# A Perceiver layer on one core: the order of five engines in the row part, the last steps, the end, and 64 unread products

## The chip, the cores and the metric

The kernel runs on one core of a Trainium2 chip. Five engines work side by side and wait for each other by semaphores: TensorE (PE) multiplies, VectorE (DVE), ScalarE (ACT) and GpSimd (POOL) work on rows, SyncE (SP) issues most of the transfers. The metric is the device time of one execution in microseconds (us), the median of some runs.

## The reference

Inputs are x (64 x 32 x 256, so 2048 rows of 256) and a context of 64 x 257 x 256. Three parts each add to x: attention to the context, a time and a channel mix along the sequences, and experts, of which each row takes two.

```python
# _L0_xattn_ref(q, k, v, ...): 16 heads of 16
attn = jax.nn.softmax(jnp.einsum('bhqd,bhkd->bhqk', qh, kh) * scale, axis=-1)
out = jnp.einsum('bhqk,bhkd->bhqd', attn, vh)
return out @ Wo.T + bo

# _L0_attn_ref(x, ...): along the sequence, C = 256, I = 1024
h = rmsnorm(x, ln1_w)
sh = shift(h)
xk = h * time_mix_k + sh * (1 - time_mix_k)      # xv and xr likewise
k = xk @ W_key
v = xv @ W_value
r = jax.nn.sigmoid(xr @ W_recept)
# wkv_scan, step by step along the sequence:
ekt = jnp.exp(jnp.clip(u + kt, -20.0, 20.0))
out = (a + ekt * vt) / (b + ekt + 1e-08)
ek = jnp.exp(jnp.clip(kt, -20.0, 20.0))
a, b = ew * a + ek * vt, ew * b + ek
x = x + r * wkv @ W_out
h = rmsnorm(x, ln2_w)                            # shift and mix to xk and xr
k2 = jnp.square(jax.nn.relu(xk @ W_key2))
r2 = jax.nn.sigmoid(xr @ W_recept2)
return x + r2 * (k2 @ W_value2)

# _L0_ffn_ref(x, ...): 8 experts, 2 for each row
gate = jax.nn.softmax(flat_x @ w_gate.T, axis=-1)
topk_scores, topk_idx = jax.lax.top_k(gate, TOP_K)
h = jax.nn.gelu(jnp.einsum('td,edh->teh', flat_x, W1) + b1, approximate=False)
y = jnp.einsum('teh,ehd->ted', h, W2) + b2
out = jnp.einsum('ted,te->td', y, cw)            # cw: the two scores, else 0

x = x + _L0_xattn_ref(_layernorm(x), ctx_1024, ctx_1024, ...)
x = x + _L0_attn_ref(_layernorm(x), ...)
x = x + _L0_ffn_ref(_layernorm(x), ...)
```

Shapes, biases' reshaping and the pieces that repeat are left out, and some lines are drawn together.

## The kernel before

All products run in float16, with each float32 factor split into a high and a low half and three passes per product (high by high, high by low, low by high).

The first part, 16 tiles of cross attention in a loop, fills the time up to about 547 us. Then comes the row part: the 2048 rows are 4 chunks of 512, each of 4 tiles of 128 rows. It is a pipeline of steps s = 0 to 5, one after the other in each engine's program. In step s the time mixing of chunk s (tm), the channel mixing of chunk s-1 (cm) and the routing of chunk s-2 (rt) are done, and the front of chunk s+1 (nx) is prepared. The order within a step is written out by hand in the functions named `step`, one for each engine; only semaphores tie the engines together.

The names that matter: key(f), for f = 0 to 7, is TensorE's product for 128 of the 1024 hidden columns (L803, six products of 512 columns). ScalarE takes relu, square and the high half of each (L503, L507, L511), GpSimd subtracts to get the low half (k2_lo_of, L315). The value rows (L901, L940 in step 4) multiply the 1024 hidden columns back, 24 products of 256 columns per tile. The gate rows r2 (L803 with 256 columns) are followed by ScalarE's tanh (L559). rw_high and rw_lo (L515, L315) split the scan's result for wout (L803, 24 products of 256 columns), whose sums VectorE normalizes (time_end, L743 to L751); TensorE transposes the outcome (L820), ScalarE copies it (L593), GpSimd takes the difference of neighbouring rows (difference, L315), and with it VectorE mixes (L762). The scan is wkv_below and wkv_ratio (L700 to L719), once per half of the columns. kvr is key, value and receptance of the next chunk.

Routing of a chunk: ScalarE normalizes its rows (third_norm, L527), TensorE transposes them (L820) and multiplies by the gate (choose, L858), ScalarE takes the scores and their exponent (L519, L533), VectorE makes the softmax and the two choices (gates, L666 to L679), TensorE counts who takes which expert (takers, L866, L867), VectorE works out places (L689 to L695), and GpSimd scatters the rows to memory, four indirect transfers per chunk and choice (scatter, L356).

The experts are 23 tiles of 256 rows (L1272 transposes, L1315 and L1296 products), in the order of experts 7 to 0. Their weights come from memory and are split by GpSimd (split, L331 to L333), expert 7's within the steps 4 and 5. At the end the outputs of the experts are gathered by row for the first and the second choice (L1088). GpSimd weights and adds the first (combine, L1102, L1104), VectorE the second (L1261), and SyncE sends four groups of rows out (L1073).

## Time and profile before

| | us |
|---|---|
| median of 3 runs | 1127.01 (1126.87 to 1127.71) |
| the profiled execution | 1127.51, span 1125.7 |
| PE, DVE, ACT, POOL busy | 947.0, 715.1, 554.6, 742.9 |
| granted TensorE clock, mean | 0.923 |

The span is what the profiler saw between the first and the last instruction; 1.81 us of the execution lie around it. The page divides the span into 40 slices: from the 32nd to the 39th TensorE is busy nine tenths or more (the experts), in the slices 20 to 27, most of the row part, five to nine tenths, and four and two tenths in the 28th and the 30th, which are step 4 with its end and the gap in front of the experts. Busy shares are means over stages with different limits, so the rows below are from the timelines of single steps. A clock of 1.00 is 2.4 GHz.

### The profile page before, as it was taken

Reading aid. Unit: us, or ns where it says so; the run is one execution under the profiler, and the core shown is the slowest. Engines: PE = TensorE matmul, PEld = TensorE weight load, DVE = VectorE, ACT = ScalarE, POOL = GpSimd, SP = SyncE. Lnnn points to the kernel's source line nnn. Section 1 sums busy time; section 2 is a strip of 40 time slices with the busy share of each in tenths; the row PEclk is TensorE's granted clock in tenths of the full one; section 3 lists DMA queues with packets and bytes.
Section 4 is the critical chain, followed back from the end, with each engine's and each line's share of the span. In section 5 each row is a group of like instructions: output and inputs, shape, how many; then the busy total and the mean of one; then the engine's idle time right before and its main releaser. Section 6 shows DMA issues by size and latency. Waiting matters only on the chain.

```text
span 1125.7 us, 27381 instructions
## 1 busy us (share of the span) xinstructions
PE 947.0 (84%) x9069; PEld 720.0 (64%) x9070; DVE 715.1 (64%) x1433; ACT 554.6 (49%) x1186; POOL 742.9 (66%) x1032
## 2 busy tenths in 40 slices
PE   4656899999999999997659797884926999999993
PEld 3334677777777777775334554453625888888883
DVE  5423577777777777777487585886155666753343
ACT  0332466666666666664315465462514455454550
POOL 8489766666666666665227475656848999980495
PEclk9877899999999999999679898987967999999997
DMA  8001133332232222283000000200113554531325
GB/s 302 1 19 53 38 93 91 88 89 79 79 87 81 79 79 79 80 229 90 1 1 1 1 1 1 75 5 33 66 55 115 173 167 138 167 107 56 107 79 168
DMA packets 96410, 91.58 MB, mean 81 GB/s; under 512 B 4592, under 2 KB 89712, under 8 KB 96112
## 3 DMA queue, kind: packets, MB, share of 16 engines
q1 hardware_dynamic: 51824, 46.98, 13.8%
q0 software_dynamic: 7424, 25.17, 6.9%
q10 hardware_dynamic: 37120, 18.88, 6.2%
q8 instruction: 25, 0.41, 0.2%
q14 instruction: 17, 0.14, 0.0%
HBM read 53.79 MB, written 37.22 MB: 81 GB/s over the span
## 4 chain that ended last, share of the span: by engine, by line
PE 65%; DVE 12%; POOL 11%; ACT 5%; issue 5%; DMA 1%; POOLq 0%; DVEq 0%; SPq 0%; ACTq 0%
PE PS L1315 10%; PE PS L1296 9%; PE PS L803 9%; PE PS L1797 6%; PE PS L1826 6%; PE PS L1814 6%; PE PS L1787 5%; PE PS L1841 4%; POOL arena L315 2%; PE PS L901 2%; PE PS L1845 1%; DVE arena L1711 1%; PE PS L820 1%; PE PS L1755 1%; ACT arena L1590 1%
## 5 line engine op out<-in xcount | busy, mean ns | idle before, releaser
L1590 ACT ACTIVATE arena<-PS 128x640 f16<-128x640 f32 x128 | 90.0, 704 | 184.3 <-PE PS L1845 184.3
L803 PE MATMUL PS<-arena 128*128 128x512 f16 (+1 forms) x768 | 151.4, 360 | 16.9 <-POOL arena L315 8.8
L1250 DVE TENSOR_TENSOR arena<-arena 128x1024 f16<-128x1024 f32 x46 | 107.3, 2352 | 89.2 <-ACT arena L1137 89.0
L1692 DVE SCALAR_TENSOR_TENSOR arena<-PS,arena 128x640 f16<-128x640 f32 x128 | 105.4, 824 | 73.3 <-ACT arena L1590 73.3
L803 PEld LDWEIGHTS PS<-arena 128*128 128x128 f16 x768 | 78.7, 103 | 84.1 <-POOL arena L315 9.8
L1315 PE MATMUL PS<-arena 128*128 128x256 f16 x1104 | 126.9, 276 | 1.6 <-DVE arena L1204 1.6
L315 POOL TENSOR_TENSOR arena<-arena 128x512 f16<-128x512 f32 (+1 forms) x64 | 85.4, 1353 | 60.5 <-ACT arena L515 28.9
L1721 DVE TENSOR_REDUCE arena<-PS 128x2 f32<-128x514 f32 x128 | 88.6, 692 | 57.5 <-PE PS L1814 57.5
L1296 PE MATMUL PS<-arena 128*128 x1104 | 124.3, 273 | 0.1
L1315 PEld LDWEIGHTS PS<-arena 128*128 x1104 | 108.9, 99 | 15.5 <-issue 2.0
L1296 PEld LDWEIGHTS PS<-arena 128*128 128x128 f16 x1104 | 107.7, 98 | 13.1 <-issue 0.4
L1797 PE MATMUL PS<-arena 128*128 128x256 f16 x768 | 108.1, 278 | 6.8 <-DVE arena L1679 6.8
L1787 PE MATMUL PS<-arena 128*128 128x257 f16 x768 | 109.6, 279 | 1.4 <-ACT arena L1569 1.4
L1826 PEld LDWEIGHTS PS<-arena 128*128 128x128 f16 x2304 | 77.9, 98 | 47.3 <-issue 46.2
L1615 ACT ACTIVATE arena<-PS,arena 128x257 f32<-128x257 f32 x256 | 106.9, 473 | 1.2 <-DVE arena L1721 1.1
L1814 PE MATMUL PS<-arena 64*128 64x257 f32 x512 | 91.9, 436 | 10.4 <-POOL arena L1479 9.9
L1146 ACT ACTIVATE arena<-PS,arena 128x256 f32<-128x256 f32 x184 | 76.8, 472 | 40.1 <-PE PS L1315 39.3
L1491 POOL TENSOR_SCALAR arena<-arena 128x128 f16<-128x128 f32 x128 | 38.1, 298 | 88.6 <-DVE arena L1702 86.1
L1826 PE MATMUL PS<-arena 128*128 128x65 f16 x2304 | 92.9, 195 | 3.5 <-issue 1.7
L1797 PEld LDWEIGHTS PS<-arena 128*128 128x128 f16 x768 | 74.8, 99 | 22.0 <-DVE arena L1679 11.2
L1787 PEld LDWEIGHTS PS<-arena 128*128 128x128 f16 x768 | 75.1, 100 | 13.1 <-ACT arena L1569 1.8
L1841 PE MATMUL PS<-arena 128*128 128x128 f32 x512 | 82.9, 285 | 0.0
(237 smaller groups left out, 1837.5 us busy)
## 6 DMA issues: line engine op xcount, KB each, us to landing
routed<-arena ACTq DMA_DIRECT2D x16, 1152.0 KB, 6.1
arena<-in_ctx_t SPq DMA_DIRECT2D x64, 257.0 KB, 2.8
arena<-in_w POOLq DMA_DIRECT2D x16, 1024.0 KB, 6.3
returned<-arena SPq DMA_DIRECT2D x1, 5888.0 KB, 27.8
arena<-routed SPq DMA_DIRECT2D x23, 256.0 KB, 2.7
returned<-arena SPq DMA_DIRECT2D x23, 256.0 KB
arena<-in_b SPq DMA_DIRECT2D x23, 128.0 KB, 2.9
arena<-in_w_all SPq DMA_DIRECT2D x1, 2312.0 KB, 12.1
```

The lines of the kernel that those rows point to most:

```text
L315: return g.tensor_tensor(out, a, b, ALU.subtract)
L803: ins = te.matmul(out, lhs(a), rhs(b), start=n == 0, stop=n == last)
L1250: v.tensor_tensor(hid16[:, par, f, LO], gel[:, f], hid16[:, par, f, HI], ALU.subtract).then_inc(g_lo, 1)
L1296: ins = te.matmul(PS[:, 5 + par, D * u:D * (u + 1)], hid16[:, par, f, a, P * u:P * (u + 1)], weights(e, b, W2_AT + (2 * f + b) * D, D), st ...
L1315: ins = te.matmul(PS[:, 1 + f // 2, RT * (f % 2):RT * (f % 2 + 1)], weights(e, a, (2 * k + a) * FF + P * f, P), x16[:, par, k, b], start=m ...
L1615: ins = s.activation(Pr[:, j, h], PS[:, 2 * j + h, 0:SK], ACT.Exp, bias=nm[:, j, h:h + 1])
L1692: v.scalar_tensor_tensor(PT[:, LO], PS[:, 6:8].rearrange("p a n -> p (a n)")[:, 0:5 * P], P_SCALE, PT[:, HI], ALU.mult, ALU.subtract).then ...
L1787: ins = te.matmul(PS[:, 4, 0:SK], W16[:, k, a, WK + P * j:WK + P * (j + 1)], ctx16[:, par, k, b, 0:SK], start=m == 0, stop=m == 5)
L1797: ins = te.matmul(PS[:, 5, 0:D], ctx16[:, par, k, a, P * j:P * (j + 1)], W16[:, k, b, WV:WV + D], start=m == 0, stop=m == 5)
L1814: ins = te.matmul(PS[:, 2 * j + h, 0:SK], Qbd[heads, b // 2, j, b % 2], Kt[heads, b % 2, j, 0:SK], start=True, stop=True)
L1826: ins = te.matmul(PS[:, 2 * (1 - j), OUT0 + 65 * h:OUT0 + 65 * (h + 1)], lhs, rhs, start=m == 0, stop=m == len(terms) - 1)
L1841: te.transpose(PS[:, 6, P * (2 * h + k):P * (2 * h + k + 1)], Pr[:, j, h, P * k:P * (k + 1)], ident)
```

## The change

In the steps 1 to 3 TensorE takes the gate rows of a tile between two keys, the choice after all keys, and two of the four value tiles after wout. ScalarE takes the tanh of the gates and the scores behind the key loop, and rw_high(1) and the exponent ahead of the next front's high half. VectorE does the softmax and the choices right after the scan. GpSimd's scatters move forward by up to a step; of the difference and the third rows' statistic, the latter comes first in step 3.

In step 4 the rows of chunk 2 are normalized, transposed and chosen ahead of the keys; the counts of these are taken between the value products; VectorE splits the weights of expert 7 (split_last, two instructions per matrix), and GpSimd loads those of expert 6 in step 4. At the end of step 4 TensorE multiplies 26, and after the last counts 38 products of 512 columns into a bank that nobody reads afterwards (keep_busy). At the end of the kernel GpSimd issues the second gathers right behind the first; ScalarE weights the first after its last tile, and GpSimd adds.

```diff
         if s < NC:
+            if s == NC - 1:
+                scatter(0, 0)
             if cm:
...
                 first_rs(s + 1)
-            if s >= 3:
-                scatter(s - 3, 0)
             if tm:
                 rw_lo_of(1)
-            if s >= 3:
-                scatter(s - 3, 1)
+            if s == NC - 1:
+                scatter(0, 1)
             if tm:
...
                 euv_of(s + 1, 0)
+            if s == NC - 1:
+                third_rs()
             if tm:
...
                 difference(d2T, h2T).then_inc(d2_t, 1)
-            if cm:
+            if cm and s < NC - 1:
                 third_rs()
+            if s == NC - 1:
+                scatter_tile(1, 0, 0)
+                scatter_tile(1, 0, 1)
         elif s == NC:
-            pool.wait_ge(h2_n, NC)
-            split_w1(NE - 1)
+            scatter_tile(1, 0, 2)
+            scatter_tile(1, 0, 3)
             for f in range(FC):
                 k2_lo_of([f])
-                scatter_tile(1, f // CT, f % CT)
+                if f < CT:
+                    scatter_tile(1, 1, f)
+            pool.wait_ge(w1_ready, 1)
+            load_w1(NE - 2)
+            pool.wait_ge(w2_ready, 1)
+            load_w2(NE - 2)
+            scatter(2, 0)
             third_rs()
-            scatter(2, 0)
             scatter(2, 1)
...
             scatter(NC - 1, 1)
-            pool.wait_ge(back_ready, 1)
-            split_w2(NE - 1)
             pool.wait_ge(routed_sent[NC - 1], 2 * CT * 16)
             pool.sem_inc(chunks_in, 1)
+            pool.wait_ge(back_ready, 1)
...
+        def routed_columns():
+            third_norm()
+            act.wait_ge(x3_ps, r + 1)
+            for k in range(KC):
+                ins = a.activation(x3T[:, k], PS[:, 2 + k], ACT.Copy)
+            ins.then_inc(x3_out, 1)
+
+        def channel_gates():
+            for p in range(2):
+                act.wait_ge(r2_ps, c * 2 + p + 1)
+                a.activation(r2N[:, 2 * p:2 * p + 2], PS[:, 2 + p].rearrange("p (a n) -> p a n", a=2), ACT.Tanh,
+                             scale=0.5 / WS).then_inc(r2_out, 1)
+
+        if s == NC:
+            routed_columns()
         if cm:
...
             gate_out(s, 1)
-        if rt:
-            third_norm()
-            act.wait_ge(x3_ps, r + 1)
-            for k in range(KC):
-                ins = a.activation(x3T[:, k], PS[:, 2 + k], ACT.Copy)
-            ins.then_inc(x3_out, 1)
+        if rt and s != NC:
+            routed_columns()
         if cm:
+            if s == NC:
+                scores_out()
             relu(0)
...
                 square(f - 1)
+                if f == 3 and s == NC:
+                    channel_gates()
                 if f < FC:
...
                 square_hi(f - 1)
-                if f == 3:
-                    for p in range(2):
-                        act.wait_ge(r2_ps, c * 2 + p + 1)
-                        a.activation(r2N[:, 2 * p:2 * p + 2], PS[:, 2 + p].rearrange("p (a n) -> p a n", a=2), ACT.Tanh,
-                                     scale=0.5 / WS).then_inc(r2_out, 1)
+                if f == 1 and s == NC:
+                    exponent()
                 if f == 4 and tm:
                     rw_high(0)
-                if f == 5 and rt:
+            if s < NC:
+                channel_gates()
+                if rt:
                     scores_out()
-                if f == 7 and s == NC:
-                    exponent()
         else:
...
             front_rows(s + 1)
+        if tm and s:
+            rw_high(1)
+        if rt and s < NC:
+            exponent()
+        if nx:
             front_high(s + 1)
...
             first_norm(s)
-        if tm:
+        if s == 0:
             rw_high(1)
-        if rt and s < NC:
-            exponent()
         if tm:
...
+    def split_last(f32, loaded, at_col, form, ready, **sizes):
+        dve.wait_ge(loaded, 16)
+        w = experts[:, NE - 1, at_col:at_col + W2_AT].rearrange(form, a=2, **sizes)
+        own.link(v.tensor_scalar(w[:, :, HI], f32, WS, None, ALU.mult))
+        v.scalar_tensor_tensor(w[:, :, LO], f32, WS, w[:, :, HI], ALU.mult, ALU.subtract).then_inc(ready, 1)
+
     def step(s, tm, cm, rt, nx):
...
             wkv_below(s, 0)
+        if s == NC:
+            places(s - 3)
         if cm:
...
                                            ALU.mult, ALU.add).then_inc(mixed2, 1)
-        if s in (NC - 1, NC):
+        if s == NC - 1:
             places(s - 3)
...
             wkv_ratio(s, 1)
+        if rt:
+            gates_shift(r)
+            gates(r)
+        if s == NC:
+            dve.wait_ge(h2_n, NC)
+            dve.wait_ge(mix2_lo, 4 * NC)
+            split_last(w1f, w1_in, 0, "p (k a f) -> p k a f", w1_ready, k=KC)
+            places(r)
+            split_last(w2f, w2_in, W2_AT, "p (f a d) -> p f a d", w2_ready, f=FC)
+        if s > NC:
+            places(r)
         if nx:
             front_low(s + 1)
-        if rt:
-            gates_shift(r)
-        if s >= NC:
-            gates(r)
-        if s > NC:
-            places(r)
         if tm:
...
             channel_end(s, c)
-        if s == NC:
-            places(r)
-        if rt and s < NC:
-            gates(r)
...
+    def keep_busy(n):
+
+        for _ in range(n):
+            te.matmul(PS[:, 7], W16[:, 0, HI, WK2:WK2 + P], W16[:, 0, HI, WK2:WK2 + 512], start=True, stop=True)
+
     def step(s, tm, cm, rt, nx):
...
             transposed((2, 3), xn3[:, r % 2], x3_ps)
+            if s == NC:
+                choose(r)
+
+        def channel_rows(tiles):
+            rows_out(2, lambda i: [(lambda part, k=k: mix216[:, 1, k, part, P * i:P * (i + 1)], w(k, WR2, D)) for k in range(KC)], r2_ps, tiles)
+
         def key(f):
...
             need(pe, x3_out, s - 1)
-            rows_out(2, lambda i: [(lambda part, k=k: mix216[:, 1, k, part, P * i:P * (i + 1)], w(k, WR2, D)) for k in range(KC)], r2_ps)
-        if rt:
+            if s == NC:
+                channel_rows(range(CT))
+            else:
+                for f in range(3, FC):
+                    key(f)
+                    if f < FC - 1:
+                        channel_rows([f - 3])
+        if rt and s != NC:
             choose(r)
         if cm and s < NC:
-            for f in range(3, FC):
-                key(f)
             value_rows([0, 1])
...
             first_rows(s + 1)
-        if cm and s < NC:
-            value_rows([2])
         if tm:
...
         if cm and s < NC:
-            value_rows([3])
+            value_rows([2, 3])
         if s == NC:
...
                         ins.then_inc(val_ps, 1)
-            takers(r)
+                if f == 2:
+                    takers(r)
+            keep_busy(26)
         if nx:
...
             takers(r)
+            keep_busy(38)
...
         tiles = slice(CT * c, CT * (c + 1))
-        pool.wait_ge(gather_in[n][c], CT * 16)
-        for t in range(CT * c, CT * (c + 1)):
-            k = own.mark(g.tensor_scalar(gathered[:, n, t], gathered[:, n, t], weight[:, n, t:t + 1], 0.0, ALU.mult, ALU.add))
-        pool.wait_ge(pool_step, k)
+        pool.wait_ge(weighted, c + 1)
         g.tensor_tensor(x_all[:, tiles], x_all[:, tiles], gathered[:, n, tiles], ALU.add).then_inc(first_added, 1)
...
     for c in range(NC):
-        combine(0, c)
-    for c in range(NC):
         tiles_stored(c + 1)
         gather(1, c)
+    for c in range(NC):
+        combine(0, c)
...
     expert_tiles(act, step)
+    for c in range(NC):
+        act.wait_ge(gather_in[0][c], CT * 16)
+        for t in range(CT * c, CT * (c + 1)):
+            ins = a.activation(gathered[:, 0, t], gathered[:, 0, t], ACT.Copy, scale=weight[:, 0, t:t + 1])
+        ins.then_inc(weighted, 1)
...
     v = nc.vector
```

TensorE in step 2, behind the transposes of chunk 0's rows (first row): L803 512 are keys or kvr, L803 256 gate rows or wout, L858 the choice, L901 value rows. Before:

```order
L820 MATMUL PS<-arena 128x128 x8
L803 MATMUL PS<-arena 128x512 x18
L803 MATMUL PS<-arena 128x256 x24
L858 MATMUL PS<-arena 128x8 x8
L803 MATMUL PS<-arena 128x512 x30
L901 MATMUL PS<-arena 128x256 x48
L820 MATMUL PS<-arena 128x128 x8
L901 MATMUL PS<-arena 128x256 x24
L803 MATMUL PS<-arena 128x256 x24
L901 MATMUL PS<-arena 128x256 x24
L803 MATMUL PS<-arena 128x512 x24
```

The same place now; L836 answers to L803, L853 to L820, L891 to L858, L945 to L901:

```order
L853 MATMUL PS<-arena 128x128 x8
L836 MATMUL PS<-arena 128x512 x24
L836 MATMUL PS<-arena 128x256 x6
L836 MATMUL PS<-arena 128x512 x6
L836 MATMUL PS<-arena 128x256 x6
L836 MATMUL PS<-arena 128x512 x6
L836 MATMUL PS<-arena 128x256 x6
L836 MATMUL PS<-arena 128x512 x6
L836 MATMUL PS<-arena 128x256 x6
L836 MATMUL PS<-arena 128x512 x6
L891 MATMUL PS<-arena 128x8 x8
L945 MATMUL PS<-arena 128x256 x48
```

The 24 gate rows, one block of four tiles before, now stand in four blocks of 6 between keys; the choice stands behind all keys.

TensorE at the start of the experts: L867 and L870 are the last counts, L1281 and L1282 read the table of tiles, L1272 transposes tile 0. Before:

```order
L867 MATMUL PS<-arena 128x8
L870 MATMUL PS<-arena 128x32
L1281 TENSOR_LOAD arena
L1281 ISA x2
L1282 TENSOR_LOAD arena
L1282 ISA x2
L1272 MATMUL PS<-arena 128x128 x4
```

Now, with L909 the unread products:

```order
L903 MATMUL PS<-arena 128x32
L909 MATMUL PS<-arena 128x512 x38
L1332 TENSOR_LOAD arena
L1332 ISA x2
L1333 TENSOR_LOAD arena
L1333 ISA x2
L1323 MATMUL PS<-arena 128x128 x4
```

The 38 products stand between the last count and the reading of the table, so the engine issues them before it waits for tile 0.

GpSimd at the end of the kernel: L1088 gathers, L1094 waits for stored tiles, L1102 weights, L1104 adds. Before:

```order
L1088 DMA arena<-returned,arena 128x256 x16
L1102 TENSOR_SCALAR arena<-arena 128x256 x4
L1104 TENSOR_TENSOR arena<-arena 128x1024
L1102 TENSOR_SCALAR arena<-arena 128x256 x4
L1104 TENSOR_TENSOR arena<-arena 128x1024
L1102 TENSOR_SCALAR arena<-arena 128x256 x4
L1104 TENSOR_TENSOR arena<-arena 128x1024
L1102 TENSOR_SCALAR arena<-arena 128x256 x4
L1104 TENSOR_TENSOR arena<-arena 128x1024
L1094 TENSOR_LOAD arena
```

Now, from the second group of the second gathers on (L1137 gathers, L1143 waits, L1150 adds):

```order
L1143 TENSOR_LOAD arena
L1143 ISA x2
L1143 TENSOR_LOAD arena
L1143 ISA x2
L1137 DMA arena<-returned,arena 128x256 x4
L1143 TENSOR_LOAD arena
L1143 ISA x2
L1143 TENSOR_LOAD arena
L1143 ISA x2
L1137 DMA arena<-returned,arena 128x256 x4
L1150 TENSOR_TENSOR arena<-arena 128x1024 x4
```

The gathers now stand ahead of the adds, and GpSimd no longer weights.

## Rows read from the trace of the kernel before

**Rows 1.** Timelines of steps 1, 2: start, duration, engine, line, operation, count, [idle <-releaser].

```profile
630.81 0.69 DVE L719 SCALAR_TENSOR_TENSOR arena<-arena 128x512 f32<-128x512 f32 x1
...
658.78 2.74 DVE L762 SCALAR_TENSOR_TENSOR arena<-arena 128x512 f32<-128x512 f32 x4 [4.48 <-POOL arena L315]
...
689.22 1.52 DVE L719 SCALAR_TENSOR_TENSOR arena<-arena 128x512 f32<-128x512 f32 x1
...
693.68 2.07 ACT L457 ACTIVATE arena<-arena 128x256 f32<-128x256 f32 x4 [4.01 <-POOL arena L306]
...
700.72 0.62 ACT L515 ACTIVATE arena<-arena 128x512 f16<-128x512 f32 x1
...
702.62 4.46 PE L803 MATMUL PS<-arena 128*128 128x256 f16 x24 [2.25 <-POOL arena L315]
...
709.53 5.50 PE L803 MATMUL PS<-arena 128*128 128x512 f16 x24
714.87 1.04 PE L820 MATMUL PS<-arena 128*128 128x128 f32 x8
...
721.36 6.65 DVE L762 SCALAR_TENSOR_TENSOR arena<-arena 128x512 f32<-128x512 f32 x4
```

**Rows 2.** Timelines of step 3, by engine.

```profile
752.28 1.53 DVE L719 SCALAR_TENSOR_TENSOR arena<-arena 128x512 f32<-128x512 f32 x1
...
757.22 1.13 POOL L356 DMA_INDIRECT routed<-arena  x1 [0.17 <-issue]
...
764.41 2.78 PE L803 MATMUL PS<-arena 128*128 128x256 f16 x24
...
781.00 3.63 DVE L762 SCALAR_TENSOR_TENSOR arena<-arena 128x512 f32<-128x512 f32 x4
```

**Rows 3.** Timelines of steps 4 and 5, TensorE and ScalarE.

```profile
796.73 1.85 PE L858 MATMUL PS<-arena 128*128 128x8 f32 x16
...
802.07 1.48 PE L940 MATMUL PS<-arena 128*128 128x256 f16 x12 [2.18 <-ACT arena L559]
...
817.67 1.49 PE L940 MATMUL PS<-arena 128*128 128x256 f16 x12 [1.07 <-POOL arena L315]
...
825.86 2.07 ACT L527 ACTIVATE arena<-arena 128x256 f32<-128x256 f32 x4 [10.75 <-POOL arena L389]
...
827.99 1.97 PE L820 MATMUL PS<-arena 128*128 128x128 f32 x8 [7.75 <-ACT arena L527]
831.13 3.58 PE L858 MATMUL PS<-arena 128*128 128x8 f32 x16 [1.18 <-ACT arena L547]
```

**Rows 4.** Timelines of the end, GpSimd and VectorE.

```profile
1076.19 2.80 POOL L1102 TENSOR_SCALAR arena<-arena 128x256 f32<-128x256 f32 x4
...
1094.61 2.35 POOL L1104 TENSOR_TENSOR arena<-arena 128x1024 f32<-128x1024 f32 x1
1097.11 0.99 POOL L1088 DMA_INDIRECT arena<-returned,arena  x1
...
1108.83 3.25 DVE L1261 SCALAR_TENSOR_TENSOR arena<-arena 128x256 f32<-128x256 f32 x8
...
1120.68 1.67 DVE L1261 SCALAR_TENSOR_TENSOR arena<-arena 128x256 f32<-128x256 f32 x4 [1.61 <-DMA arena<-returned,arena]
```

**Rows 5.** Timeline of GpSimd in step 2: the last key splits.

```profile
687.04 4.71 POOL L315 TENSOR_TENSOR arena<-arena 128x512 f16<-128x512 f32 x3 [0.17 <-ACT arena L511]
```

**Rows 6.** Groups of VectorE's instructions, by form: busy us, mean ns, idle before.

```profile
L1639 DVE TENSOR_SCALAR arena<-arena 128x2048 f16<-128x2048 f32 x1 | 1.6, 1559 | 1.9 <-DMA arena<-in_w_all 1.9
L1640 DVE SCALAR_TENSOR_TENSOR arena<-arena 128x2048 f16<-128x2048 f32 x1 | 2.3, 2291 | 0.0
```

**Rows 7.** Windows: us, busy of PE, PEld, DVE, ACT, POOL, then granted clock, DMA.

```profile
831.00:855.00 24.00, 5.52 (x31) 4.81 (x32) 15.70 (x69) 1.10 (x4) 14.08 (x14) 0.50 0.28 89
```

**Rows 8.** Timeline of TensorE at the start of the experts.

```profile
851.88 1.12 PE L1272 MATMUL PS<-arena 128*128 128x128 f32 x4 [11.92 <-DMA arena<-routed]
854.60 5.24 PE L1315 MATMUL PS<-arena 128*128 128x256 f16 x24 [1.60 <-DVE arena L1204]
```

More of the change, by code:

```diff
@@ L1000, in perceiver_layer @@
         assert at["yS"] <= ARENA * 4 - NE * 2 * W2_AT * 2
-        (table_ready, region_filled, chunks_in, b1_in, t_ps, x_hi_out, x_lo_out, hid_ps, gel_out, g_hi, g_lo, y_ps, y_out, back_ready, first_added, added, stored, rows_filled) = [
+        (table_ready, region_filled, chunks_in, b1_in, t_ps, x_hi_out, x_lo_out, hid_ps, gel_out, g_hi, g_lo, y_ps, y_out, back_ready, weighted, first_added, added, stored, rows_filled) = [
             sem(n) for n in ("table_ready region_filled chunks_in b1_in t_ps x_hi_out x_lo_out hid_ps gel_out g_hi g_lo y_ps y_out "
-                             "back_ready first_added added stored rows_filled").split()]
+                             "back_ready weighted first_added added stored rows_filled").split()]
         xg_in = [sem("xg_in0"), sem("xg_in1")]
```

## The prediction, made before the changed kernel ran

> **The bound.** I read the windows and the timeline of the steps that the change touches (547 to 855 us), then the expert tiles and the end; the first stage is not touched. In a step of the row part two stretches follow each other. The long one runs from L762, VectorE's mixing of a chunk for the channel part, to the last L719 of the scan; in step 2 it goes from 658.78 to 690.74 (689.22 + 1.52) [rows 1], and VectorE is all but unbroken in it. I call its end T. The short one runs from T to the next L762 and is a chain over five engines: 27.3 us in step 1 (631.50 to 658.78), 30.6 in step 2 (690.74 to 721.36) [rows 1] and 27.2 in step 3 (753.81 to 781.00) [rows 2]. In step 2 the reader sees ScalarE's rw_high (L515) only at 700.72, 10 us after T, because the eight keys, the gates and the next chunk's front stand ahead of it; TensorE's wout product (L803, 702.62) waits for it, and behind wout come value rows, kvr and the transposes of 714.87 [rows 1]. Step 4 bounds itself by keys and value products, then by the normalization, transposes and choice of the last rows [rows 3]. The expert tiles are TensorE's alone, so they only shift. At the end GpSimd weights and adds before it starts the second gathers at 1097.11, and VectorE's last group waits for these until 1120.68 [rows 4].
>
> **T to L762.** With the gate rows spread between the keys, the eight keys run through and their splits end earlier: three of them still run at 687.04 for 4.71 us, to 691.75, 1.0 behind T [rows 5]. If they are done by T, the path is: rw_high, GpSimd's split and TensorE's start, 1.90 by the row (700.72 to 702.62); wout 2.65 (the row of 764.41 has 2.78 for 24, of which neighbours overlap some 0.15); 48 value rows in place of 24, two such groups, 5.25; two kvr products, 5.35 (709.53 to 714.87); and from the transposes' start to L762, 6.49 by the row (714.87 to 721.36) [rows 1, 2]. In these 6.49 VectorE's gates stood last; they now run right after T, beside wout and kvr, so I take 4.75: transposes 1.04, and an estimated 3.7 for ScalarE's copy and GpSimd's difference. It cannot be less than 1.04 nor, by the row, more than 6.49. Sum 19.9. Step 1 gains 27.3 - 19.9 = 7.4. In step 2 rw_high also stands behind the next front's rows, which start when the splits end; I take 1.1 (between 0 and 5.0, since in the row they end 693.68 + 2.07, 5.0 behind T), and gain 30.6 - 21.0 = 9.6. In step 3 there is no kvr. There wout's start to L762 takes 16.6 before (764.41 to 781.00) [rows 2]. The gates leave its end and stand ahead of wout's sums, and the third rows' statistic moves ahead of the difference; these I put at nothing together, by estimate within 2 us either way. 1.9 + 16.6 = 18.5 gives 27.2 - 18.5 = 8.7. The choice of chunk 0's places moves into step 3's long stretch, -0.4 by estimate (it waits for its counts behind TensorE's kvr). Together 25.3.
>
> The gates' tanh behind the key loop costs nothing as long as the value rows cover it. The scatters that move forward, 1.13 each (757.22) [rows 2], sit where GpSimd waits for ScalarE or VectorE; a group of four without that cover would cost 4.5.
>
> **Step 4.** The choice of the last but one chunk leaves the key path, 1.85 (796.73); the wait for the gates ahead of the first value products goes, 2.18 (802.07); so does the last wait for a split, 1.07 (817.67) [rows 3]. The x3 transposes of the same step now run under the mixing; of their slow price, 1.97 for eight (827.99), I take 0.8 (0 to 1.97). That is 5.9. With 25.3 the last value product, 819.16 before, ends at 788.0.
>
> Expert 7's weights, taken off GpSimd, cost VectorE twice 1.56 + 2.29 = 7.7 us [rows 6]. They run beside the value products and end at about the same time as these. Then the last normalization follows (in the row 8.8 later, 825.86 + 2.07); I charge -0.4 for the splits' end and for four scatters ahead of the statistic (nothing if covered, -4.5 if all four stand in the way).
>
> Beside each other GpSimd and VectorE slow down: the four L762 took 6.65 at 721.36, and 2.74 at 658.78, so one lock-out costs 3.9 [rows 1]. The Trainium skill ("SBUF — State Buffer", SBUF: two separate sides) says that GpSimd and VectorE hold their shared port pair exclusively, and that the other engine waits out the whole instruction. By that rule the four long splits would push every GpSimd split of step 4 behind them and add an estimated 1.6 us; the rows only bear out that such lock-outs occur.
>
> **Unread products.** TensorE's granted clock is 0.50 from 831 to 855, its lower level of 1.2 GHz [rows 7], with pauses of 7.75 ahead of 827.99 and 11.92 ahead of 851.88 [rows 3, 8]. At this clock eight transposes take 1.97 against 1.04 (714.87) [rows 1, 3], sixteen choices 3.58 against 1.85 [rows 3], the first half of tile 0's products 5.24 where 24 such take 2.78 [rows 2, 8]. One product of 512 columns takes 5.35 / 24 = 0.22 fast [rows 1], so 26 take 5.8, which fits the 7.75. They can give back 0.93 + 1.73 = 2.66; nothing is lost unless they outlast the pause. TensorE still waits 2 us behind them, so I take 1.0 (0 to 2.66). The 38 begin after a pause with the clock low: 8.5 us fast, 16.9 slow, in 11.92. If half go slow they end in time and the tile's first half saves up to 2.46; but tile 1's rows have to land as well, so I take 0.8 (-5.0 to 2.46).
>
> A rule speaks against the first term. The Trainium skill ("TensorE: Matmul & The Clock Gate", Part 4: PE-mode transpose) says that transposes don't bring the full clock. By it the 0.93 would not come and the term would be lower by an estimated 0.4; the two rows of eight transposes, 1.04 and 1.97, disagree: transposes behind busy products ran at the fast rate.
>
> **The end.** GpSimd issues the second gathers right behind the first, where its weighting began (1076.19) and not at 1097.11, so 20.9 earlier, and the last of them, for which VectorE waits until 1120.68, lands about 1100 [rows 4]. ScalarE's sixteen weightings, 8.3 at most by the row of four in 2.07 (693.68) [rows 1], start when its last hidden tile is done and lie beside TensorE's last products; uncovered they would hold the first group by what is left of them. GpSimd adds four times at 2.35 (1094.61) [rows 4], the last about 1111. VectorE's four groups, 1.65 each (3.25 for two), then follow one another from 1108.83: to 1115.4, and about 0.35 more for the adds beside them, instead of 1120.68 + 1.67 = 1122.35. Gain 6.5; it is 0 if the gathers still end where they did, and 6.9 at most.
>
> **Sum.** 25.3 + 5.9 - 0.4 + 1.0 + 0.8 + 6.5 = 39.1. The profiled execution took 1127.51 (span 1125.7 and 1.81 around it): 1088.4. The median of the runs lies 0.5 lower, so I say 1088.
>
> **Rivals.**
> A. The unread products give nothing: the clock falls again in the 2 us left, or nothing waits for TensorE there. For it: the pause is longer than the 26 products. 1088 + 1.8 = 1090.
> B. The key splits still end 1.0 behind T, as the row has it [rows 5]. Then one value group of 2.65 and transposes of 1.04 stand between them and wout, which starts at T + 4.7 instead of T + 1.9: 2.8 in each of three steps, 8.4, so 1096; with the splits another 2 us later 1102. For it: GpSimd needs 1.57 per split (4.71 / 3), 12.6 for eight, and TensorE's keys with gate rows 48 x 0.22 + 24 x 0.11 = 13.2, so neither has slack. Against it: the keys no longer stop.
> C. The end does not shorten, since the second gathers wait for stored tiles: 1088 + 6.5 = 1094.5. Against it: which tiles they need is counted from the routing, and by the reference's routing of the given inputs 19 of the 23 tiles hold rows.
> D. The 38 products stay slow throughout and hold tile 0: 1088 + 5.8 = 1094.
> E. Slower. VectorE now works on gates and weight splits where it stood idle, and GpSimd on scatters; each meeting may hold one of them as at 721.36, 3.9 us. From 10 lock-outs on the path on (39.1 / 3.9) the gain is gone; with four in each of three steps and one in step 4, 13, it is 50.7 lost: 1139. Against it: most GpSimd instructions are short.
> That the change doesn't do what it says I give no share: the order of instructions shows each move.
>
> **Chances.** Forecast 0.46, A 0.17, B 0.17, C 0.06, D 0.08, E 0.06. A measurement of this kernel tells 0.2% (2.3 us) from no change. E at 10 lock-outs is no change, 0.02; beyond, slower, 0.04; the rest is faster, 0.94. The range reaches down to 1079, where the unread products give all (2.66 + 2.46 in place of 1.8, 3.3 more) and each of three short stretches is 1.8 shorter (5.4), and up to 1102, B's longer form.
>
> **Signs.** rw_high within 1 us of T, wout 2 us behind T, and L762 at T + 20, 21 and 18.5; T to T unchanged at 32 in the long stretch. Step 4: no wait of TensorE at its first value product, none at its last. After the 26 products eight transposes of 1.04 and choices of 1.85; after the 38 a first half of tile 0 in 2.6. At the end the last gather before TensorE's last product and four VectorE groups in a row. Wrong it would be if the splits of the keys end behind T, if L762 rows of 6 us multiply, or if TensorE is still multiplying unread products when tile 0's rows have landed.

## The result, and the profile after

The changed kernel takes 1098.32 us (median of 4 runs, 1097.21 to 1099.56) against 1127.36 of the kernel before; the ratio is 0.974, with a 95% interval of 0.9723 to 0.9757. That is 29 us less, where the prediction said 39 (1088) and a range of 1079 to 1102. The profiled execution is the longest of the four, 1099.56 with a span of 1097.8. Against the profiled execution before, stage by stage:

| stretch | before | after | gain | forecast |
|---|---|---|---|---|
| up to the mixing (L762, now L794) of step 1 | 600.66 | 601.42 | -0.8 | 0 |
| short stretch (T to mixing), step 1 | 27.28 | 19.65 | 7.6 | 7.4 |
| short stretch, step 2 | 30.62 | 22.00 | 8.6 | 9.6 |
| short stretch, step 3 | 27.19 | 18.00 | 9.2 | 8.7 |
| long stretch (mixing to T), step 1 | 30.84 | 32.65 | -1.8 | 0 |
| long stretch, step 2 | 31.96 | 31.97 | 0.0 | 0 |
| long stretch, step 3 | 32.45 | 34.65 | -2.2 | -0.4 |
| step 4, mixing to the last value product | 38.15 | 34.72 | 3.4 | 5.9 |
| from there to the last normalization | 8.77 | 8.89 | -0.1 | -0.4 |
| from there to the last choice (26 products) | 6.78 | 5.90 | 0.9 | 1.0 |
| from there to tile 0's transposes | 17.17 | 17.16 | 0.0 | 0 |
| experts, to TensorE's end (38 products) | 256.30 | 258.25 | -1.9 | 0.8 |
| end | 17.52 | 12.54 | 5.0 | 6.5 |
| sum | 1125.7 | 1097.8 | 27.9 | 39.1 |

The timelines of the steps 1 to 3 after the change, where [rows 1, 2] stand before (L743 answers to L719, L794 to L762, ScalarE's L524 to L515, TensorE's L836 to L803, GpSimd's L315 stays). Columns are start, duration, engine, line, operation, tiles, count, and in brackets the idle time ahead and what ended it:

```profile
633.38 0.69 DVE L743 SCALAR_TENSOR_TENSOR arena<-arena 128x512 f32<-128x512 f32 x1
...
634.11 0.63 ACT L524 ACTIVATE arena<-arena 128x512 f16<-128x512 f32 x1 [1.57 <-DVE arena L743]
...
636.02 2.79 PE L836 MATMUL PS<-arena 128*128 128x256 f16 x24 [2.34 <-POOL arena L315]
...
653.72 2.74 DVE L794 SCALAR_TENSOR_TENSOR arena<-arena 128x512 f32<-128x512 f32 x4 [5.55 <-POOL arena L315]
...
674.21 9.28 POOL L315 TENSOR_TENSOR arena<-arena 128x512 f16<-128x512 f32 x6 [0.88 <-ACT arena L524]
...
687.77 0.61 ACT L524 ACTIVATE arena<-arena 128x512 f16<-128x512 f32 x1
...
689.67 2.79 PE L836 MATMUL PS<-arena 128*128 128x256 f16 x24 [0.66 <-POOL arena L315]
...
707.69 2.74 DVE L794 SCALAR_TENSOR_TENSOR arena<-arena 128x512 f32<-128x512 f32 x4 [4.50 <-POOL arena L315]
...
714.82 0.19 DVE L713 TENSOR_TENSOR arena<-PS,arena 128x32 f32<-128x32 f32 x1 [4.38 <-PE PS L900]
...
724.62 3.22 DVE L740 TENSOR_TENSOR arena<-arena 128x512 f32<-128x512 f32 x1
...
744.81 2.78 PE L836 MATMUL PS<-arena 128*128 128x256 f16 x24
...
760.34 2.74 DVE L794 SCALAR_TENSOR_TENSOR arena<-arena 128x512 f32<-128x512 f32 x4 [2.51 <-POOL arena L315]
```

In step 1 rw_high starts at T (633.38 + 0.69) and wout 1.9 behind it, as the sum had it. In step 2 the splits of the keys end at 683.49, two microseconds ahead of T at 685.69, but ScalarE takes the next front's rows first, so rw_high starts 2.1 behind T and wout 4.0. In step 3 wout starts 2.5 behind T (742.34). There VectorE stands idle for 4.38 behind its mixing, until TensorE has counted chunk 0, and later needs 3.22 for one addition.

Wout itself takes 2.79 in the steps 1 and 2. In the kernel before it took 4.46 in both, in step 2 by [rows 1] and in step 1 by this row:

```profile
641.14 4.46 PE L803 MATMUL PS<-arena 128*128 128x256 f16 x24 [2.26 <-POOL arena L315]
```

Step 4 and the start of the experts, TensorE, VectorE and GpSimd, where [rows 3, 8] stand before (L986 are value products, L781 the second instruction of a weight split, L909 the unread products, L853 transposes, L891 choices, L1323 and L1366 the first tiles):

```profile
776.94 1.47 PE L986 MATMUL PS<-arena 128*128 128x256 f16 x12
...
788.95 4.58 POOL L315 TENSOR_TENSOR arena<-arena 128x512 f16<-128x512 f32 x2 [1.24 <-ACT arena L520]
...
789.39 3.13 DVE L781 SCALAR_TENSOR_TENSOR arena<-arena 128x2048 f16<-128x2048 f32 x1
...
793.58 1.48 PE L986 MATMUL PS<-arena 128*128 128x256 f16 x12 [1.67 <-POOL arena L315]
...
794.90 5.78 PE L909 MATMUL PS<-arena 128*128 128x512 f16 x26
...
804.00 1.10 PE L853 MATMUL PS<-arena 128*128 128x128 f32 x8 [3.32 <-ACT arena L536]
...
806.27 3.58 PE L891 MATMUL PS<-arena 128*128 128x8 f32 x16 [1.17 <-ACT arena L548]
...
814.94 10.40 PE L909 MATMUL PS<-arena 128*128 128x512 f16 x38
...
827.01 0.66 PE L1323 MATMUL PS<-arena 128*128 128x128 f32 x4 [1.67 <-DMA arena<-routed]
...
829.27 4.46 PE L1366 MATMUL PS<-arena 128*128 128x256 f16 x24 [1.60 <-DVE arena L1255]
...
834.99 0.66 PE L1323 MATMUL PS<-arena 128*128 128x128 f32 x4 [1.26 <-DMA arena<-routed]
...
838.54 6.30 DVE L1301 TENSOR_TENSOR arena<-arena 128x1024 f16<-128x1024 f32 x2 [1.54 <-ACT arena L1183]
```

The wait of 2.18 ahead of the first value product is gone; the one ahead of the last has grown from 1.07 to 1.67, and beside it two of GpSimd's key splits take 4.58 while VectorE splits weights. Behind the 26 products the transposes are fast (1.10), the choices are not (3.58). Behind the 38, TensorE waits once more for tile 1's rows. The granted clock of the window 806 to 830, the one that answers to [rows 7] in its place before the experts, is 0.71 in place of 0.50 (window view: us, then busy time of PE, PEld, DVE, ACT and POOL with counts, clock, DMA share, GB/s):

```profile
806.00:830.00 24.00, 15.62 (x71) 8.82 (x72) 15.73 (x69) 1.25 (x4) 9.14 (x10) 0.71 0.22 73
```

The end, GpSimd and VectorE, where [rows 4] stand before (L1150 adds, L1312 the last groups):

```profile
1078.88 9.28 POOL L1150 TENSOR_TENSOR arena<-arena 128x1024 f32<-128x1024 f32 x4 [3.83 <-ACT arena L1203]
...
1085.90 8.48 DVE L1312 SCALAR_TENSOR_TENSOR arena<-arena 128x256 f32<-128x256 f32 x16
```

VectorE's sixteen follow one another, but take 8.48, not 6.6; GpSimd's last adds lie beside the first of them.

### The profile page after: what moved, and what is told of

The parts are those of the page before. It is cut to its first block, busy times and chain, and to the rows that moved or that the text cites. A ratio compares the mean times of both kernels' runs of the same rounds, so it can differ in the third digit from the quotient of the medians.

```text
span 1097.8 us, 27508 instructions
## 1 busy us (share of the span) xinstructions
PE 954.7 (87%) x9133; PEld 725.1 (66%) x9134; DVE 719.2 (66%) x1437; ACT 561.0 (51%) x1202; POOL 719.5 (66%) x1010
## 4 chain that ended last, share of the span: by engine, by line
PE 64%; POOL 13%; DVE 12%; issue 5%; ACT 5%; DMA 1%; DVEq 0%; SPq 0%; POOLq 0%; ACTq 0%
PE PS L1347 10%; PE PS L1366 10%; PE PS L836 7%; PE PS L1848 6%; PE PS L1877 6%; PE PS L1865 6%; PE PS L1838 5%; PE PS L1892 5%; POOL arena L315 3%; PE PS L945 2%; DVE arena L737 2%; PE PS L1896 1%; DVE arena L1762 1%; PE PS L1806 1%; ACT arena L1641 1%
## 5 line engine op out<-in xcount | busy, mean ns | idle before, releaser
L1301 DVE TENSOR_TENSOR arena<-arena 128x1024 f16<-128x1024 f32 x46 | 101.9, 2233 | 92.4 <-ACT arena L1183 92.4
L836 PE MATMUL PS<-arena 128*128 128x512 f16 (+1 forms) x768 | 146.4, 352 | 15.4 <-POOL arena L315 7.3
L836 PEld LDWEIGHTS PS<-arena 128*128 128x128 f16 x768 | 76.8, 101 | 79.8 <-POOL arena L315 8.2
L1366 PE MATMUL PS<-arena 128*128 128x256 f16 x1104 | 126.1, 275 | 1.6 <-DVE arena L1255 1.6
L1366 PEld LDWEIGHTS PS<-arena 128*128 x1104 | 108.8, 99 | 14.9 <-issue 1.8
L315 POOL TENSOR_TENSOR arena<-arena 128x512 f16<-128x512 f32 (+1 forms) x64 | 87.3, 1385 | 34.1 <-ACT arena L524 22.7
```

What stands on the lines that cost most here:

```text
L315: return g.tensor_tensor(out, a, b, ALU.subtract)
L836: ins = te.matmul(out, lhs(a), rhs(b), start=n == 0, stop=n == last)
L1301: v.tensor_tensor(hid16[:, par, f, LO], gel[:, f], hid16[:, par, f, HI], ALU.subtract).then_inc(g_lo, 1)
L1366: ins = te.matmul(PS[:, 1 + f // 2, RT * (f % 2):RT * (f % 2 + 1)], weights(e, a, (2 * k + a) * FF + P * f, P), x16[:, par, k, b], start=m ...
```

## The experiments

My theory after the result: the moves do what the sum said in the short stretches, and what is missing went to meetings of VectorE and GpSimd, to a wait for counts in step 3, and to unread products that are too few or in no one's way. The rival: the keys' own chain bounds the steps, as in rival B of the prediction. Every time here is the median of 4 or 5 runs; the kernel before, run between them, had 1127.7 to 1128.9. The runs of one kernel lie up to 6 us apart, so for a microsecond or two I read the stretches in the profile. They repeat to 0.4 where nothing was touched, but for three short ones that are 1.3 longer: step 2 with the counts earlier (23.34) and with the weight splits moved (23.26), and step 1 with the scatters later (20.96). In these wout took 4.46, 4.38 and 4.10, and 2.79 in the changed kernel's execution behind the same wait. The row of the run with the weight splits moved:

```profile
688.99 4.38 PE L838 MATMUL PS<-arena 128*128 128x256 f16 x24 [0.66 <-POOL arena L315]
```

So one profile can't tell such a microsecond from an effect. All runs are edits of the changed kernel.

**No 26 products.**

```diff
-    keep_busy(26)
```

> The changed kernel without the 26 unread products at the end of step 4; the 38 stay. Theory: they gave the eight transposes behind them the fast rate (1.10 in the changed kernel) and nothing else, since TensorE then waits once more and the sixteen choices stay at 3.58. Without them: transposes 1.97, choices 3.58, the first choice 0.9 later, 1099.2 us. Rival: they gave nothing (1098.3), since a transpose's rate shows in no later start. A third: more hangs on them, choices slower still, 1101 or more.

Measured: 1098.4 us. TensorE's timeline behind the last value products:

```profile
803.30 1.97 PE L853 MATMUL PS<-arena 128*128 128x128 f32 x8 [8.94 <-ACT arena L536]
...
806.44 3.58 PE L891 MATMUL PS<-arena 128*128 128x8 f32 x16 [1.17 <-ACT arena L548]
```

From the last value product (794.36) to the last choice it takes 15.66, 0.87 more than with the products (795.06 to 809.85, 14.79): exactly the transposes' 1.97 less 1.10. The median cannot show 0.9. Nor does every execution have it: behind the 26 products and a wait of 3.3 the transposes took 1.09 or 1.10 in six profiles, and 1.97 in three others, of the runs with the scatters later, the gate rows in one block and the value rows back.

**No 38 products.**

```diff
-    keep_busy(38)
```

> The changed kernel without the 38 unread products ahead of the experts. Theory: they give nothing. Tile 0's first half goes from 4.46 back to 5.24, but TensorE waits for tile 1's rows behind it (1.26 in the changed kernel), so this wait shrinks by as much: 1098.3 us. Rival: they give the 0.8 that the prediction counted, 1099.1 or more. Rival on the other side: they hold back something and the time falls below 1097.

Measured: 1099.89 us, with runs from 1097.56 to 1101.43. TensorE at the first tiles:

```profile
827.19 1.11 PE L1322 MATMUL PS<-arena 128*128 128x128 f32 x4 [11.91 <-DMA arena<-routed]
...
829.90 4.18 PE L1365 MATMUL PS<-arena 128*128 128x256 f16 x24 [1.60 <-DVE arena L1254]
...
833.92 0.60 PE L1322 MATMUL PS<-arena 128*128 128x128 f32 x4
```

Without them tile 1 follows 6.73 behind tile 0, and 7.98 with them in the changed kernel; tile 0's first half is no slower (4.18 against 4.46). But the other nine profiles with the 38 have 6.54 to 7.45 in place of the 7.98, and the two without them at the end of this section 7.46 and 7.72, so executions differ by as much as the products could give. From tile 0's transposes to VectorE's last bias it takes 256.1, as in the kernel before (256.3). The profiles show no gain from the 38. The median lies where the rival put it, 1.6 above the changed kernel's, but the runs are 3.9 apart, so a gain of about a microsecond is not excluded.

**Counts earlier.**

```diff
-    if s in (NC - 1, NC):
+    if s == NC:
         takers(s - 3)
...
+    if s == NC - 2:
+        takers(0)
     if nx:
         for i in range(2, 6):
             kvr(s + 1, i)
```

> The changed kernel with chunk 0's counts (TensorE's 16 small products) moved from behind the 48 kvr products to ahead of the last four kvr at the end of step 2. Theory: VectorE's wait of 4.38 for them in step 3 is on the path, and the long stretch of step 3, 34.65 in the changed kernel, falls by 3.5 to 4.4, to about 30.7: 1094.4 us. Rival: the long stretch is held by meetings with GpSimd instead (one VectorE addition took 3.22 there), and these come again: at most 1 us gained, 1097.5.

Measured: 1097.76 us. The long stretch of step 3 falls from 34.65 to 27.93, more than I expected, and the short one grows from 18.00 to 24.71: the sum stays (52.65 and 52.64). ScalarE shows why; its sixth relu waits for GpSimd:

```profile
732.55 0.60 ACT L512 ACTIVATE arena<-PS 128x512 f32<-128x512 f32 x1 [5.98 <-POOL arena L315]
```

GpSimd's splits stood behind chunk 0's scatters (724.25 to 731.27). The wait for the counts was not alone on the path.

**Scatters later, and both.**

```diff
-    if s == NC - 1:
-        scatter(0, 0)
     if cm:
         k2_lo_of(range(3))
...
+    if s == NC - 1:
+        for i in range(2):
+            scatter_tile(0, 0, i)
     if tm:
         rw_lo_of(1)
     if s == NC - 1:
-        scatter(0, 1)
+        for n, i in ((0, 2), (0, 3), (1, 0), (1, 1)):
+            scatter_tile(0, n, i)
```

The last two of the chunk follow the power behind y_var.

> The changed kernel with chunk 0's first scatters in step 3 taken from ahead of GpSimd's key splits: two stand behind the last split, two and two more behind rw_lo, two behind the statistic's power. Theory: in the run with earlier counts ScalarE waited 5.98 for a split that stood behind these scatters, so they hold the key chain; without them the splits of step 3 end earlier. But here the first half of the scan still waits for the counts, and with it rw_high(0) in the key loop, so the gain is small: 0.5 to 1.5, 1097.3 us. Rival: the scatters alone hold step 3: 3 us or more, 1095.

> Both moves in step 3: chunk 0's counts ahead of the last kvr, and its scatters behind the key splits. Theory: either alone leaves the other in the way (long stretch 27.93 but short stretch 24.71 with the counts alone, a sum of 52.64 as in the changed kernel, 52.65); together the sum of the two stretches of step 3 falls to 47 to 49: 1094 us. Rival: the sum stays at 52 or above, and the keys' own pace bounds step 3: 1098.

Measured: 1096.76 and 1095.85 us. Step 3's two stretches sum to 50.25 with the scatters alone (32.19 + 18.06) and to 49.56 with both (31.51 + 18.05), from 52.65. So the scatters were worth 2.4, more than the 0.5 to 1.5 expected, and the counts 0.7 on top, less than expected: 49.56 is above the 47 to 49. VectorE is then held by meetings with the splits again (two of its rows of 0.69 take 1.52 and 1.53 there).

**Weight splits out of the value products.** GpSimd's load_w2(NE - 2) moves behind scatter(2, 1); on VectorE, in step 4 (conditions and two waits left out):

```diff
     gates_shift(r)
+    split_last(w1f, ...)
     gates(r)
-    split_last(w1f, ...)
     places(r)
-    split_last(w2f, ...)
...
     channel_end(s, c)
+    dve.wait_ge(x2_rs, NC)
+    split_last(w2f, ...)
```

> The changed kernel with VectorE's split of expert 7's weights moved out of the value products: the first matrix between the two halves of chunk 2's softmax, where VectorE waits for ScalarE's exponent, the second behind the last rows' statistic; GpSimd's load of expert 6's second matrix moves behind its scatters. Theory: the splits held GpSimd's last key splits (two in 4.58), and TensorE's last wait of 1.67 came of that; it falls to 0.3 or less, and the row part ends 1.4 to 2 earlier: 1096.7 us. Rival: the last key split is late by itself (1.07 of wait before the change, too): 1098.3. Slower: the first matrix delays the softmax and with it the choices: 1100.

Measured: 1094.42 us, 3.9 less. TensorE at the end of step 4:

```profile
787.70 5.40 PE L988 MATMUL PS<-arena 128*128 128x256 f16 x48
...
792.94 5.77 PE L911 MATMUL PS<-arena 128*128 128x512 f16 x26
...
800.84 1.39 PE L855 MATMUL PS<-arena 128*128 128x128 f32 x8 [2.12 <-ACT arena L536]
```

The last 48 value products run without a wait. From the mixing (761.14) to their end it takes 32.0, where the changed kernel takes 34.7 and the prediction's sum, without any charge for the splits, 32.25. The transposes behind start 7.7 after that, and 8.9 in the changed kernel. In the changed kernel the last key split is done before GpSimd issues the load that was moved, so that move has no part in the 2.8 by which the stretch falls. It has one in the 1.2 behind: there GpSimd takes the last rows' statistic at 800.51, behind four scatters, though VectorE had it ready at 799.20; here the scatters are over in time (797.36 for 797.26).

**The end: weighting earlier.** weigh(chunks) is the loop over the groups that stood behind the tiles.

```diff
+    def step_weigh(j, i, par):
+        if last_tile(j):
+            weigh(range(2))
+        step(j, i, par)
-    expert_tiles(act, step)
+    expert_tiles(act, step_weigh)
+    weigh(range(2, NC))
```

> The changed kernel with ScalarE's weighting of the first two groups moved ahead of its last expert tile, so that GpSimd's four adds are over when VectorE's last four groups begin. Theory: beside the adds VectorE's sixteen took 8.48; alone they take 6.6, so the time falls by 1.8: 1096.5 us. Rival: the sixteen are as slow without the adds, and the time stays at 1098.3. Slower: the weighting holds the last tile's hidden rows: 1100.

Measured: 1106.63 us, slower. VectorE, GpSimd and TensorE at the end:

```profile
1071.38 11.53 DVE L1309 TENSOR_TENSOR arena<-arena 128x1024 f16<-128x1024 f32 x2 [4.62 <-ACT arena L1183]
...
1071.43 9.26 POOL L1150 TENSOR_TENSOR arena<-arena 128x1024 f32<-128x1024 f32 x4
...
1083.06 7.79 PE L1355 MATMUL PS<-arena 128*128 x48 [6.71 <-DVE arena L1309]
...
1091.49 6.41 DVE L1320 SCALAR_TENSOR_TENSOR arena<-arena 128x256 f32<-128x256 f32 x16
```

The half that was expected came: without adds beside them the sixteen take 6.41. But the four adds now start in the same moment as VectorE's low halves of the last tile, two instructions of 1.23 each elsewhere; they take 11.53, the first alone 10.40, until the adds are over, and TensorE waits 6.71 for them. It came out slower, then, but not by the weighting on ScalarE, as the expectation has it: the adds hold the last tile.

**Gate rows in one block.**

```diff
-        if s == NC:
-            channel_rows(range(CT))
-        else:
+        channel_rows(range(CT))
+        if s != NC:
             for f in range(3, FC):
                 key(f)
-                if f < FC - 1:
-                    channel_rows([f - 3])
```

> The changed kernel with the gate rows of the steps 1 to 3 in one block behind the third key again; all else as in the changed kernel. Theory: the spread is what lets the key splits end by the end of the scan. In one block the keys stop 2.6 longer, the splits end later, and the sum of the two stretches grows by 1.5 to 2.5 in each of the three steps: 1104 us; the long stretch of step 1 falls from 32.7 towards 30.8, since fewer splits lie beside it. Rival: rw_high's new place and the gates' new place make the whole gain, and the time stays within 1 us of 1098.3.

Measured: 1100.43 us. The three pairs of stretches are 30.97 + 21.68, 32.22 + 23.70 and 34.81 + 17.88, in sum 161.26 against 158.92: 2.3 more, not 4.5 to 7.5. The long stretch of step 1 goes back from 32.65 to 30.97, as the theory has it: with the spread more key splits lie beside VectorE's scan, and that costs 1.7 of the 3.6 that it gains in the short stretches.

**rw_high back.**

```diff
-    if tm and s:
-        rw_high(1)
     if rt and s < NC:
         exponent()
...
         first_norm(s)
-    if s == 0:
+    if tm:
         rw_high(1)
```

> The changed kernel with ScalarE's rw_high(1) back behind the next front's high half and the first normalization in all steps, all else as in the changed kernel. Theory: rw_high's place is the largest piece of the short stretches. In step 1 it would start 3.6 later (634.11 to about 637.7), in step 2 4.2 later (687.77 to 692.1), in step 3 2.1 later (behind the first normalization): the sum of the stretches grows by 8 to 10, 1107 us. Rival: TensorE has other work to fill, and less than 4 is lost: 1102.

Measured: 1109.74 us; the stretches sum to 171.67, 12.75 more (short ones 23.64, 28.38, 19.90). This is the largest piece that was undone by itself. TensorE's wout in step 1:

```profile
637.34 4.25 PE L834 MATMUL PS<-arena 128*128 128x256 f16 x24 [4.88 <-POOL arena L315]
```

It waits 4.88 in place of 2.34, and after that wait takes 4.25 in place of 2.79. In step 1 it is 4.0 that is lost, 2.5 of it the wait and 1.5 the slower products.

**Value rows back.**

```diff
+    if cm and s < NC:
+        value_rows([2])
     if tm:
         pe.wait_ge(rw_lo, s * 2 + 2)
...
-        value_rows([2, 3])
+        value_rows([3])
```

> The changed kernel with the third tile's value rows back ahead of wout in the steps 1 to 3. Theory: wout starts 2.6 later in each step, but the value rows behind it are 2.6 fewer, so in the steps 1 and 2, where TensorE's products from wout to the transposes are in line, the short stretch stays within 0.6; in step 3, where wout's sums and their statistic are in line, it grows by 2.6: 1101 us. Rival: each step loses 2.6, 1106. Other rival: nothing changes, since VectorE's gates are late anyway, 1098.

Measured: 1100.33 us. In the steps 1 and 2 the short stretch is shorter, 18.03 and 19.96 (by 1.6 and 2.0, where at most 0.6 was expected), as the products fill the pause that TensorE has there:

```profile
632.37 2.78 PE L945 MATMUL PS<-arena 128*128 128x256 f16 x24
...
634.99 2.78 PE L836 MATMUL PS<-arena 128*128 128x256 f16 x24
```

In step 3 it is 2.3 longer, as expected. The long stretch of step 2 takes 34.93 in place of 31.97; VectorE's rows there have several of 1.53 for 0.69, beside GpSimd's splits.

**The moves together.** The edits of the weight splits, the counts, the scatters, the earlier weighting and the missing 38, and further:

```diff
-    keep_busy(26)
+    keep_busy(34)
...
     for c in range(NC):
+        if c == NC - 1:
+            combine(0, 0)
+            combine(0, 1)
         tiles_stored(c + 1)
         gather(1, c)
-    for c in range(NC):
+    for c in range(2, NC):
         combine(0, c)
```

> The moves together: weight splits out of the value products, step 3's counts earlier and its scatters later, no 38 products, 34 in place of 26, and at the end two of GpSimd's four adds ahead of its last four gathers (ScalarE weights two groups ahead of its last tile), so that no add meets VectorE's hidden rows or its last groups. Theory: the gains add: 3.9 (the row part's end with the splits moved), 3.1 (step 3), 2.0 at the end (VectorE's sixteen in 6.5), and 34 products that last until the last rows are normalized give the choices their fast 1.85, 1.7: 1098.3 - 10.7 = 1087.6 us. Rival: the choices stay slow, since TensorE waits 1.2 for ScalarE between transposes and choices: 1089.3. Slower: an add meets the last tile's hidden rows as before, 1095.

Measured: 1088.74 us, ratio to the kernel before 0.9654 (0.9636 to 0.9672). That is 9.6 below the changed kernel, and its slowest run (1091.58) is faster than the fastest of that (1097.21). TensorE's last choices, and VectorE's last groups:

```profile
788.57 7.50 PE L916 MATMUL PS<-arena 128*128 128x512 f16 x34
...
796.45 1.10 PE L860 MATMUL PS<-arena 128*128 128x128 f32 x8 [0.38 <-ACT arena L541]
...
798.73 1.95 PE L898 MATMUL PS<-arena 128*128 128x8 f32 x16 [1.18 <-ACT arena L553]
...
1074.18 6.41 DVE L1331 SCALAR_TENSOR_TENSOR arena<-arena 128x256 f32<-128x256 f32 x16
```

With 34 products TensorE pauses 0.38 and not 3.32 ahead of the transposes, and the choices behind them run at 1.95, although it waits another 1.18 in between.

**The moves together, and value rows.** The run above with value_rows([2]) ahead of wout where s < NC - 1.

> The moves together, and the third tile's value rows ahead of wout in the steps 1 and 2 (not in step 3). Theory: there TensorE waits 1.2 and 0.7 for ScalarE and GpSimd between the first value rows and wout, and these products fill the pause: short stretch of step 1 from 19.65 to 18.0, of step 2 from 21.98 to 20.0. The long stretch of step 2 took 34.93 in place of 31.97 in the run with the value rows back in all steps, as VectorE's and GpSimd's instructions met in another place; if that comes again the sum falls by 0.6 only: 1088.1 us; if not, by 3.6: 1085.1. Rival: the short stretches stay, and the time is 1088.7 or above.

Measured: 1088.72 us, ratio 0.9646 (0.9626 to 0.9666): no difference to the run above. The stretches do what was expected, 18.03 and 19.93 short, and 34.92 long in step 2 again, so 0.8 is left of 3.7. What was won in the short stretch went into meetings in the next long one.

## Why the prediction came out as it did

The direction, the range and the largest terms held; the size was 10 us too large, and the working shows where.

The short stretches: 25.4 measured where 25.7 were summed (7.4, 9.6 and 8.7). Wout started 9.6, 11.9 and 10.6 behind T before, and starts 1.9, 4.0 and 2.5 behind it now, so 23.7 of the 25.4 lie ahead of wout, as the mechanism had it. The mixing comes at T + 19.65, 22.00 and 18.00 for 20, 21 and 18.5. Two terms were off and all but cancel: in step 2 rw_high starts 2.1 behind T and not 1.1, and in step 3 it takes 15.5 from wout to the mixing and not 16.6. A third came true in part by luck: wout at 2.65 was read from step 3's row, with no reason why it should run at that rate in the steps 1 and 2, where it took 4.46 before. In this execution it did; in three others one wout took 4.10 to 4.46, with 1.3 more in that stretch.

The run with rw_high back puts half of the gain, 12.75, on that one move, and the run with the rows in one block 2.3 on the spread that the prediction named first. The gates' move to the place behind T was not undone by itself, so its share stays open.

"T to T unchanged at 32 in the long stretch" failed, by 1.8 in step 1 and 2.2 in step 3. In step 1 the splits that the spread brings forward lie beside the scan; with the rows in one block the 1.7 comes back. In step 3 the term of -0.4 for the places was mis-sized: the wait for the counts is 4.38. Most of it stands where the mixing itself was held before (6.65, now 2.74), which the sum had not counted on, so the places start 7.1 behind the mixing's start and not 6.6; the rest came by meetings, as the addition of 3.22, 0.63 in the kernel before. And the sentence that the scatters sit where GpSimd waits was wrong there: with both moves 3.1 come back, 2.4 with the scatters alone.

Step 4: the choice and the wait of 2.18 went as summed; "so does the last wait for a split, 1.07" did not, it became 1.67. This is the place where the rule of the Trainium skill ("SBUF — State Buffer", SBUF: two separate sides) was weighed and left out of the sum, with 1.6 by it. The trace agrees with it: two key splits take 4.58 beside VectorE's 3.13 for L781, alone 1.15 to 1.17 each, so 2.3 longer, as much as such an instruction takes alone (2.29 [rows 6]); with the splits moved the stretch falls by 2.8, to 32.0. Here the row of single lock-outs should have led to the sum.

The 26 products gave 0.9 for 1.0 in this execution, but by the transposes alone; the choices, of which I hoped for a part of 1.73, stayed slow until the pause was filled to its end by 34. The pause was taken at 7.75, but with the counts moved between the value products it is 8.9, so 3.32 of it was left and not 2. And the 0.9 is not there in every execution: in three of nine profiles with this pause the transposes were slow all the same, as rival A has it. The other rule (the Trainium skill, "TensorE: Matmul & The Clock Gate", Part 4: PE-mode transpose), as the prediction reads it, would have had the transposes slow in any case; the trace disagrees with that reading: 1.10 with the products, 1.97 without.

The 38 products: 0.8 forecast, nothing shown. They go partly slow and end in time (10.40), so rival D did not come. The working had half of them slow and still in time; by its own prices that is 12.7, more than the 11.92 of the pause, and by the same prices only some nine of the 38 were slow in the run. The bound named in the text, tile 1's rows, ends last here, with a wait of 1.26; in six of the ten profiles with the 38 TensorE does not wait for them, and tile 0's first half takes 4.44 to 5.30 in these, not 2.6. The 1.9 that the expert part is longer is no effect of theirs that I can show: the part from tile 0's transposes to VectorE's last bias takes 258.3 in this one execution, and 255.3 to 257.7 in the other profiles of this study that leave the end alone, with the 38 or without. In this execution VectorE's first two low halves took 6.30 (838.54) beside GpSimd's splits of expert 6; in the one without the 26 they took 1.23 and 1.87. What sets which execution meets in this way stays open.

The end: 5.0 for 6.5. The mechanism held, the gathers were long done; the 0.35 for adds beside the last groups should have been 1.9 (8.48 less 6.6). Rivals B, C and E did not come as written: the splits ended 6.5, 2.2 and 2.2 ahead of T, the end shortened, and lock-outs cost some microseconds, not 40.

## What to carry to other kernels

Free time on an engine is no cover for work that another engine's instructions hold up: before moving work onto VectorE or GpSimd, list what the other one runs in that window and who waits for it. When two waits end near each other, removing one shows little until the other is removed too, so sum the pair of stretches and not the one. Work without a use gave back the slow clock's whole price only where it filled the pause to its end. And a microsecond read from one profile is to be looked for in the profiles of other runs that leave the place alone.

## What the runs showed of the hardware

A waiting VectorE instruction was not served between GpSimd's instructions: a VectorE addition of 1.23 took 10.40 while four of GpSimd's ran without a gap for 9.26.

TensorE's rate behind a wait was not settled by the length of the wait. Behind 26 products and 3.3 of waiting the eight transposes took 1.09 or 1.10 in six executions and 1.97 in three; the granted clock beside them was 1.00 in the changed kernel's and 0.50 in that of the rows in one block. Wout took 2.79 behind a wait of 0.66 in seven executions, and 4.38 and 4.46 in two. After 34 products, with waits of 0.38 and 1.18, transposes and choices were fast in both profiles that have them (1.10 and 1.95).
